# Graph attention stack: order of the two code paths behind a run-time branch swapped

## What was changed

The condition is turned round and the two bodies change places, on all four engines and in all three layers. The instructions of both paths stay the same. Behind the branch the code of the factored path now comes first, and that of the general path lies between the end of the factored path and what follows the branch.

```diff
             engine.wait_ge(path_ready, l + 1)
             choice = engine.value_load(path[0:1, 0:1], min_val=0, max_val=1)
-            with engine.If(choice == 1):
+            with engine.If(choice == 0):
+                factored(l)
+            with engine.Else():
                 general(l)
-            with engine.Else():
-                factored(l)
```

## The computation

```python
h = relu(layernorm(x)); x = x + L0(h, input, adj, weight)  # softmax(where(adj, h W input^T)/0.07) @ input
h = relu(layernorm(x)); x = x + L1(h, adj, W1, a1)
h = relu(layernorm(x)); x = x + L2(h, adj, W2, a2)         # the same with elu at the end
h = relu(layernorm(x)); x = x + L3(h, adj, W3, a3)

def L1(h, adj, W, a):
    Wh = h @ W
    e = leaky_relu((Wh @ a[:128])[:, None] + (Wh @ a[128:])[None, :], 0.2)
    return softmax(where(adj > 0, e, -9e15), axis=1) @ Wh
```

## Baseline

| | |
|---|---|
| time, median of 3 (lowest to highest) | 2703.78 us (2703.54 to 2704.53) |
| profiled execution: time, span | 2703.15 us, 2701.3 us |
| PE, DVE, ACT, POOL busy | 96%, 81%, 27%, 25% of the span |
| chain that ended last, by engine | PE 91%, DVE 3%, POOL 2%, issue 2%, ACT 1%, DMA 1% |
| chain, by line | matmuls of the GAT layers (L516) 57%, of the first layer (L455) 18% |
| granted TensorE clock, mean | 0.985 of full speed |

### Profiler output for the unedited kernel

One profiled execution on the slowest core, in us unless ns is written; L12 is line 12 of the kernel. 1 busy time (PEld: TensorE's weight loads), 2 busy tenths in 40 slices (PEclk: granted clock), 3 DMA queues, 4 the chain that ended last, 5 costly groups with the idle time before them and its releaser, 6 DMA issues.

```text
span 2701.3 us, 49047 instructions
## 1 busy us (share of the span) xinstructions
PE 2588.9 (96%) x21434; PEld 2561.2 (95%) x21434; DVE 2186.3 (81%) x3080; ACT 742.8 (27%) x1011; POOL 666.9 (25%) x379
## 2 busy tenths in 40 slices
PE   4799999999999997999999979999999889999998
PEld 2699999999999996999999979999999889999998
DVE  5888888888888886888888868888888778888887
ACT  5565655666565653000000010111111000000000
POOL 0277767777766770000000000000000000000000
PEclk8999999999999998999999999999999989999999
DMA  6866666666666531222222222222222212222222
GB/s 253 303 216 214 206 203 197 216 217 212 203 215 208 187 109 49 76 84 83 78 77 77 77 66 71 77 77 77 77 77 77 77 59 71 71 71 86 73 71 83
DMA packets 73393, 339.03 MB, mean 126 GB/s; under 512 B 6848, under 2 KB 7888, under 8 KB 72528
## 3 DMA queue, kind: packets, MB, share of 16 engines
q1 hardware_dynamic: 73168, 335.78, 37.2%
HBM read 289.28 MB, written 46.47 MB: 124 GB/s over the span
## 4 chain that ended last, share of the span: by engine, by line
PE 91%; DVE 3%; POOL 2%; issue 2%; ACT 1%; DMA 1%; SPq 0%; POOLq 0%; DVEq 0%; ACTq 0%
PE ps L516 57%; PE ps L455 18%; PE ps L427 4%; PE ps L428 4%; PE ps L429 4%; POOL arena L360 2%; PE ps L384 1%; DVE arena L844 1%; PE ps L374 1%; ACT arena L632 1%; DMA stage<-adj_dram 0%; PE ps L446 0%; DVE stats L773 0%; DMA s_scr<-s_row 0%; DVE key_lo L763 0%
## 5 line engine op out<-in xcount | busy, mean ns | idle before, releaser
L964 DVE SCALAR_TENSOR_TENSOR arena<-arena,T,key_hi 128x768 f32<-128x768 f32 x1152 | 1142.8, 1015 | 248.8 <-PE ps L516 247.6
L516 PE MATMUL ps<-U,arena 128*128 128x129 f32 x9216 | 1036.5, 276 | 13.5 <-DVE arena L964 13.5
L516 PEld LDWEIGHTS ps<-U,arena 128*128 128x128 f32 x9216 | 1034.8, 193 | 14.2 <-issue 14.0
L360 POOL TENSOR_TENSOR arena<-arena,max_all 128x768 f32<-128x768 f32 x360 | 644.7, 1853 | 332.6 <-ACT max_all L655 332.6
L455 PE MATMUL ps<-U,arena 128*128 128x129 f32 x4608 | 572.7, 275 | 1.2 <-ACT arena L665 1.2
L455 PEld LDWEIGHTS ps<-U,arena 128*128 128x128 f32 x4608 | 564.1, 191 | 1.7 <-ACT arena L665 0.9
L516 PE MATMUL ps<-stage,arena 128*128 128x129 f32 x4608 | 519.6, 276 | 5.6 <-DVE arena L964 5.6
L516 PEld LDWEIGHTS ps<-stage,arena 128*128 128x128 f32 x4608 | 518.0, 193 | 6.1 <-issue 5.9
L844 DVE SCALAR_TENSOR_TENSOR arena<-stage,ps 128x768 f32<-128x768 uint8 x384 | 365.9, 953 | 153.6 <-PE ps L429 152.3
L855 DVE TENSOR_TENSOR ps<-ps,arena 128x768 f32<-128x768 f32 x352 | 340.1, 966 | 12.2
L648 ACT ACTIVATE stage<-stage 128x1536 uint8<-128x1536 int32 x192 | 282.6, 1473 | 218.8 <-DVE arena L844 190.9
(11 more groups left out here) (103 smaller groups left out, 735.0 us busy)
## 6 DMA issues: line engine op xcount, KB each, us to landing
stage<-adj_dram SPq DMA_DIRECT2D x192, 768.0 KB, 5.1
key_hi<-mask_scr SPq DMA_DIRECT2D x96, 1152.0 KB, 5.8
mask_scr<-stage SPq DMA_DIRECT2D x64, 576.0 KB, 6.4
arena<-s_scr SPq DMA_DIRECT2D x24, 384.0 KB, 4.4
G<-g_scr SPq DMA_DIRECT2D x14, 384.0 KB, 3.0
X<-x_dram SPq DMA_DIRECT2D x4, 768.0 KB, 9.4
arena<-keys_dram SPq DMA_DIRECT2D x1, 3072.0 KB, 17.7
g_scr<-key_lo SPq DMA_DIRECT2D x8, 384.0 KB, 2.8
```

Of the source, the lines that this page charges most:

```text
L360: pool.tensor_tensor(held(n), held(n), max_of(b).unsqueeze(1).to_broadcast([P, 2, WA]), ALU.subtract).then_inc(sub_done, 1)
L516: mm = pe.matmul(bank(2 * s + c // 3, 512)[:, (c % 3) * E:(c % 3 + 1) * E], pring[:, j % RING, c * P:(c + 1) * P], U_of[l][:, j, :], start ...
L964: dve.scalar_tensor_tensor(out=pring[:, j % RING, :].rearrange(two, h=2), in0=R[:, ds(q * WG, WG)].rearrange(two, h=2), scalar=T[:, j:j + ...
```

## Forecast, written ahead of the run

The prediction took the GAT layers to be bound by TensorE's unbroken stream of L516 matmuls, 57% of the chain that ended last. Its sum was 2703.8 - 3.0 (start) + 1.0 (passages) = 2701.8 us, range 2699.0 to 2705.5.

## On the chip

Change in run time: +0.15%.

The changed kernel takes 2706.83 us (median of 20 runs, 2704.26 to 2709.03) against 2702.47 us of the kernel before (20 runs, 2700.77 to 2704.53): a ratio of 1.0015 with a 95% interval of 1.0008 to 1.0022. It is 4.4 us slower. That is less than 0.2%, but the forecast pointed the other way and its range ended at 2705.5 us. The profiled execution after has a span of 2705.0 us against 2701.3 us.

The account below looks back on a forecast made before the run.

Parts of the forecast that it names:

- The gain of 3.0 us at the start of the first layer: Start of the first GAT layer: without VectorE's jump over the general path, idle time falls from 4.50 to 1.45 us.
- The jump at the end of a layer, 0.5 us at each passage: TensorE's added jump over the general path to the next `choose`: 0.5 us at each of two passages, 1.0 us together.
- the slowest outcome that I named: Each new TensorE jump costs the full 4.50 us, the first layer gains nothing: about 2716 us; chance of slower 0.06.
- Part of the delay, 0.3 of 0.8 us, hidden by the score row's transfer: At each passage a 1.45 us jump delays TensorE by 0.8 us; the row's transfer hides part, leaving 0.5 us.
- VectorE and the end of the program hide their jumps: At layer ends VectorE's 4.74 us of idle time hides its jump; behind the third layer the result's store does.
- The matmul streams unchanged: In the three GAT layers, every instruction of TensorE's L516 matmul stream stays as it is; no time change counted.

## Review

### Why the prediction was wrong

The main cause of the slowdown is TensorE's new jump over its general path at the end of a GAT layer. TensorE stands still at this jump, by all signs until the code behind the general path has been fetched, and this happens in the middle of the serial chain from the last projection of one layer to the branch decision of the next. Its idle time there grew from 0.65 to 3.49 us in the first passage between layers and to 3.13 us in the second, 2.84 + 2.48 = 5.3 us together. With TensorE's order alone put back the kernel took 2700.4 us, 2.2 us under the kernel before; with TensorE alone swapped it took 2708.57 us, 6.0 us over it.

The sum started from 2703.8 us, the median of 3 runs, where 20 runs give 2702.47 us. Counted as changes, the forecast was -2.0 us and the measurement +4.4 us.

- **The gain of 3.0 us at the start of the first layer: right.** I read VectorE's 4.50 us of idle time as the fetch behind its jump and expected 1.45 us without it. It fell to 1.96 us, in the changed kernel and with VectorE alone swapped, a gain of 2.5 us. The chain of waits of the kernel before had most of it outright: 2.91 us of "issue" between the branch and the first instruction of its target, of which 0.04 us are left in the changed kernel; a new gap of 0.43 us among the semaphore updates that follow takes back a part. That this is VectorE's own jump is shown; that a fetch fills it was not tested on VectorE. For the second and third layers the forecast counted no gain here; VectorE's idle time fell there by 0.43 and 0.12 us.
- **The jump at the end of a layer, 0.5 us at each passage: wrong, and this is the step that failed.** The passages, from VectorE's first instruction behind a layer's last matmul to the first matmul of the next, grew by 3.08 and 2.96 us. The step failed twice. First the price: I took 1.45 us for a jump on TensorE, from VectorE's idle time at the start of the third layer. Those 1.45 us are hardly a jump at all. With no jump on VectorE the same stretch takes 1.33 us in the third layer and 1.45 us in the second, for a register load, a branch and a handful of semaphore updates. A dear jump stood in the same trace, VectorE's 2.91 us, and I used it only for the gain and, with the whole 4.50 us, for the slowest outcome that I named. TensorE's jumps cost 2.84 and 2.48 us beyond its slack of 0.65 us, the idle time that it has at this place without a jump.
- **Part of the delay, 0.3 of 0.8 us, hidden by the score row's transfer: wrong, the second failure of this step.** The profile names the transfer that brings a layer's scores from DRAM as what VectorE waited for behind the branch, and I took it for the limit of that idle time (1.88 us in the second layer, 1.45 us in the third). With TensorE alone swapped it was the same 1.88 and 1.45 us, and no transfer was named. With VectorE's order swapped it was 1.45 and 1.33 us, with no transfer named in the changed kernel and with it named when TensorE's order was put back. VectorE's own sequence of register load, branch and semaphore updates set it, so the delay ahead of it was not hidden. The kernel says it as well: this instruction (L942) waits, in line 940, for the transfer of a layer's first score row, which is issued a layer earlier, and the transfer in the passage brings the last row. The chain of the kernel before shows VectorE's branch in the second layer in pieces (DVEq is its sequencer, L225 the register load, L226 the branch, L935 the first semaphore update). Only 0.48 us there, after the branch, are the jump:

```profile
1616.43 0.32 DVEq L225
...
1617.06 0.06 DVEq L226
1617.12 0.48 issue
1617.60 0.02 DVEq L935
...
1618.27 0.16 DVE arena L942
```

- **VectorE and the end of the program hide their jumps: right.** VectorE still waits 5.08 us for ScalarE's copy of the projected values in the first passage, and behind the last layer the store of the result is issued as soon as before. ScalarE, which the forecast left out, begins its table load 0.02 us after its last copy there; with VectorE, ScalarE and SyncE swapped and TensorE not, the passages took 21.84 and 24.82 us, against 22.01 and 24.64 us before.
- **The matmul streams unchanged: put at nothing, and they took 1.6 us more.** Each of the three layers' matmul streams took 0.5 to 0.6 us more in the profiled execution. The granted clock at the start of a stream differs. For the second layer's matmuls (stretch, its length, busy time and count, granted clock) first before, then after:

```profile
1621.70:1626.00 4.30, 4.30 (x23) 0.59 0.00 0
1626.00:1630.00 4.00, 4.00 (x38) 1.00 0.00 0
```

```profile
1621.40:1626.00 4.60, 4.60 (x22) 0.51 0.02 4
1626.00:1630.00 4.00, 4.00 (x38) 1.00 0.00 0
```

  At first TensorE works at the lower of its levels (1.2 GHz, half of full speed) after more than 5 us without a matmul. From the mean clocks of the two stretches I estimate 3.5 us at that level before and 4.5 us after; one microsecond more at half speed costs 0.5 us. Whether TensorE's jump brings this is open. In the three layers the streams took 531.55, 531.30 and 516.73 us before and 532.19, 531.79 and 517.21 us after; with TensorE's order put back 532.52, 531.87 and 516.94 us, no shorter in the first two; with TensorE alone swapped 531.02, 532.46 and 517.39 us. Each is one execution, and what decides when the clock rises was not settled.

How the first passage adds up, from the two timelines: +2.84 us of TensorE's idle time; +0.34 us in the projections ahead of it (granted clock 0.55 of full speed after, 0.63 before); +0.35 us from the first transpose (L499) to the next matmuls (L505), at a granted clock of 0.50 after and 0.92 before; and -0.43 us of VectorE's idle time behind the branch. This makes 3.10 us, against 3.08 measured.

That the price is not that of the jump itself but hangs on the code between it and its target was shown by leaving out TensorE's general path, but for its first semaphore update, in the first two layers. The jump stays, its target is a few instructions away, the idle time returns to 0.65 us in both passages and the kernel takes 2699.56 us, 3.0 us under the kernel before. A fetch as the reason fits what the Trainium skill says in "Runtime: NRT & Kernel Launch", section "Instruction fetch mechanics": prefetch runs only forward, and a taken branch to code outside the two pages at hand stops the engine for a fetch. The traces agree: one packet of 16.4 KB on an instruction queue falls into TensorE's 3.49 us of idle time, and none into the same stretch with the short path. How many pages TensorE has at hand no run here shows.

Left open is why the same kind of jump on VectorE cost 2.91 us in the first layer, 0.48 us in the second and about 0.1 us (1.45 against 1.33 us of idle time) in the third. Where the target lay relative to the code already fetched was not varied on VectorE.

### What to carry to other kernels

Swapping the two bodies of a branch takes no jump away: it moves the jump from the start of the hot path to its end. Ask for each engine which of the two ends lies in its slack, and order the bodies for each engine by itself: here VectorE gains 2.5 us with the hot path first, while TensorE loses 5.3 us and gains nothing, since its old jump at the branch lay within its wait for the first weights (8.27 us in the first layer). Look for "issue" directly behind a branch in the chain of waits for the price of a jump, and keep what is jumped over short if the jump ends on the critical chain.

### What the runs showed that was not expected

- A transfer named as releaser need not have set the wait. VectorE's idle time ahead of its first instruction in a layer was 1.45 us (second layer) and 1.33 us (third) in every kernel that swapped VectorE, and 1.88 and 1.45 us in the two that did not, whether the profile named the row's transfer or "issue" for it.
- A register load, a branch and some semaphore updates took time on VectorE. In the second layer of the kernel before, the load, the moves behind it and the branch took 0.69 us (1616.43 to 1617.12) and each semaphore update about 0.09 us, and none of it shows as busy.
